# A transformer block with routed experts: the first five pairs of sequences in a written-out order per engine

**Profile.** One profiled execution on the slowest core, in us unless ns is written; L12 is line 12 of the kernel. 1 busy time (PEld: TensorE's weight loads), 2 busy tenths in 40 slices (PEclk: granted clock), 3 DMA queues, 4 the chain that ended last, 5 costly groups with the idle time before them and its releaser, 6 DMA issues.

```text
span 421.7 us, 8808 instructions
## 1 busy us (share of the span) xinstructions
PE 337.2 (80%) x2068; PEld 288.3 (68%) x2068; DVE 260.0 (62%) x1047; ACT 239.1 (57%) x559; POOL 206.7 (49%) x251
## 2 busy tenths in 40 slices
PE   5848396653988999898879959859999999994990
PEld 4736285643776877788668758748888888983870
DVE  3354664874866767686749757836766766640660
ACT  3756634321665683666456637547877787750461
POOL 0772447475256437554735664664544443341450
PEclk9996867855998999899969979989999999996996
DMA  7378200013212111111201211122111111003781
GB/s 239 109 236 278 108 27 33 19 60 82 78 41 76 33 35 57 46 30 43 60 26 40 59 49 37 57 75 81 51 48 52 41 42 45 21 18 100 227 235 38
DMA packets 31968, 31.97 MB, mean 76 GB/s; under 512 B 4769, under 2 KB 27557, under 8 KB 31920
## 3 DMA queue, kind: packets, MB, share of 16 engines
q1 hardware_dynamic: 23248, 20.78, 17.3%
q0 software_dynamic: 4320, 8.53, 6.2%
q10 hardware_dynamic: 4352, 2.10, 1.7%
HBM read 20.16 MB, written 11.68 MB: 76 GB/s over the span
## 4 chain that ended last, share of the span: by engine, by line
PE 60%; another core or an unknown queue 9%; ACT 8%; DVE 8%; issue 7%; DMA 4%; POOL 1%; ACTq 1%; SPq 0%
PE bank L542 15%; PE bank L495 6%; PE bank L528 6%; PE bank L497 6%; PE bank L496 6%; PE bank L436 3%; PE bank L452 2%; PE bank L472 2%; PE bank L550 2%; ACT xs L698 2%; DMA w_raw<-moe_rows 2%; PE bank L463 2%; PE bank L651 1%; ACT t L731 1%
## 5 line engine op out<-in xcount | busy, mean ns | idle before, releaser
L1232 POOL DMA_INDIRECT moe_rows<-ysb,xrow x71 | 70.5, 993 | 123.1 <-ACT ysb L724 118.0
L542 PE MATMUL bank<-wd,hidT 128*128 x568 | 79.9, 285 | 14.8 <-ACT t L731 13.6
L542 PEld LDWEIGHTS bank<-wd,hidT 128*128 128x128 f32 x568 | 71.8, 198 | 18.6 <-issue 18.4
L1223 POOL DMA_INDIRECT expert_rows<-rows,place x64 | 62.2, 971 | 21.9 <-issue 16.8
L495 PE MATMUL bank<-w_hi,t_hi 128*128 x142 | 65.1, 459 | 7.0 <-DVE hid L1109 3.1
L750 ACT ACTIVATE hidT<-bank 128x512 f32<-128x512 f32 x71 | 42.5, 598 | 27.7 <-remote 15.4
L496 PE MATMUL bank<-w_lo,t_hi 128*128 x142 | 57.5, 405 | 0.0
L497 PE MATMUL bank<-w_hi,t_lo 128*128 x142 | 57.5, 405 | 0.0
L1113 DVE TENSOR_TENSOR hid<-hid,bank 128x512 f32<-128x512 f32 x71 | 48.8, 687 | 6.0 <-remote 3.7
L1100 DVE CAST t_hi<-t 128x128 fp32r<-128x128 f32 x71 | 17.3, 244 | 56.8 <-ACT t L731 56.6
L1109 DVE SCALAR_TENSOR_TENSOR hid<-th,bank 128x512 f32<-128x512 f32 x71 | 48.2, 679 | 4.4 <-issue 2.8
(11 more groups left out here) (157 smaller groups left out, 590.1 us busy)
## 6 DMA issues: line engine op xcount, KB each, us to landing
xrow<-expert_rows SPq DMA_DIRECT2D x71, 66.0 KB
w_raw<-weights SPq DMA_DIRECT2D x16, 256.0 KB, 4.2
w_raw<-moe_rows SPq DMA_DIRECT2D x16, 256.0 KB, 3.9
xT<-xt SPq DMA_DIRECT2D x8, 256.0 KB, 3.8
wd<-weights SPq DMA_DIRECT2D x4, 512.0 KB, 7.5
out<-xs ACTq DMA_DIRECT2D x16, 128.0 KB, 3.4
xs<-x SPq DMA_DIRECT2D x3, 512.0 KB, 4.8
moe_rows<-ysb,xrow POOLq DMA_INDIRECT x71, 2.3
```

Of the source, the lines that this page charges most:

```text
L542: last = mm(ps_y, hidT[i % 2][:, c * P:(c + 1) * P], wd[:, bass.ds(w + c * P, P)], start=(c == 0), stop=(c == NC - 1))
L1223: G.indirect_dma_start(out=expert_rows[:, :], out_offset=bass.IndirectOffsetOnAxis(ap=place[:, i, k:k + 1], axis=0), in_=rows[:, i, k, :], ...
L1232: G.indirect_dma_start(out=moe_rows[:, :], out_offset=bass.IndirectOffsetOnAxis(ap=xrow[i % XR][:, C_DST:C_DST + 1].bitcast(I32), axis=0), ...
```

**Old kernel.**

- time, median of 3 runs (lowest to highest): 419.82 us (419.08 to 423.67)
- the profiled execution's own time: 423.54 us
- its span: 421.7 us
- mean granted TensorE clock: 0.898
- busy: PE, DVE, ACT, POOL: 337.2, 260.0, 239.1, 206.7 us

**Computes.**

```python
def attn(x, W_qkv, b_qkv, W_out, b_out):              # 16 sequences x 256 tokens, D = 128, one head
    q, k, v = split(x @ W_qkv + b_qkv, 3)
    return softmax(q @ k.T / sqrt(D)) @ v @ W_out + b_out

def ffn(x, ...):                                      # 8 experts, each 128 -> 512 -> 128
    h = x + layer_norm(x, ln1_g, ln1_b) @ attn_w.T
    t = layer_norm(h, ln2_g, ln2_b)
    top_vals, top_idx = top_k(t @ gate_w.T, 2)
    rw = softmax(top_vals)
    out = sum over the two experts e of rw[e] * (silu(t @ gate_proj[e].T) * (t @ up_proj[e].T)) @ down_proj[e].T
    return h + out

x = layernorm(x + attn(x))
x = layernorm(x + ffn(x))
```

**Modification.** The loop over pairs 1 to 4 is replaced by a list of calls on each engine, in an order of its own for each. The counts of ranks (`ps_r`, `ps_t`) of the first three pairs lie in PSUM bank 6 in place of bank 7, behind the columns of `attn_w`, and the waits of `turn_n1` and `attn_w` change with that. `context` and `residual` of the fifth pair (sequences 8 and 9), so far in chunks 40 and 44, stand in the list. The tiles begin at chunk 40 in place of 42; the loop ends two chunks sooner, while the pieces of pairs 3 to 7 keep their chunks. `places(1)`, `plan_tiles(1)` and all eight sends of pair 1 stand ahead of the work of pair 4 on their engines. On the SP queue two loads of `xT` and one of `x` move ahead of the load of the down weights.

```diff
-TILE_FROM = STEADY + 2
+TILE_FROM = STEADY
...
-        ps_r = in_nr[:, 0:GT * E].rearrange("p (t e) -> p t e", t=GT)
-        ps_t = in_nr[:, 64:64 + E]
+        in_r = lambda g: (in_nr if g >= FILL - 2 else banks[6])[:, NT * A_COLS:]
+        ps_r = lambda g: in_r(g)[:, 0:GT * E].rearrange("p (t e) -> p t e", t=GT)
+        ps_t = lambda g: in_r(g)[:, GT * E:GT * E + E]
...
             load_x(2)
+            load_xt(3)
             for i in range(12, B):
                 load_piece(i)
-            load_xt(3)
+            load_xt(4)
+            load_x(3)
             for i in range(4):
                 cs = slice(i * NW // 4, (i + 1) * NW // 4)
                 sp.dma_start(wd[:, cs], w_v[:, 2, cs]).then_inc(sm["wd_in"], 16)
-            load_xt(4)
-            load_x(3)
             sp.wait_ge(sm["fill_ready"], 3)
             sp.dma_start(expert_rows[PAD_ROW:PAD_ROW + P, :], fill[:, :]).then_inc(sm["fill_done"], 16)
             load_xt(5)
...
-            for q in range(STEADY, ALL):
+            for q in range(TILE_FROM - 2, ALL):
...
             def turn_n1(g):
-                if g >= 1:
+                if g == 0:
+                    pe.wait_ge(sm["wa_ready"], 1)
+                elif g <= FILL - 2:
+                    pe.wait_ge(sm["zb_done"], 2 * g)
+                else:
                     pe.wait_ge(sm["base_done"], g)
-                else:
-                    pe.wait_ge(sm["wa_ready"], 1)
                 for j in range(GT):
...
                 pe.wait_ge(sm["n1T_sb"], g + 1)
+                if b % 2 == 0 and 1 <= g < FILL - 2:
+                    pe.wait_ge(sm["base_done"], g)
...
                     if i == 0:
                         pe.wait_ge(sm["wlo_done"], B)
+                        pe.wait_ge(sm["pT_sb"], 2 * FILL)
+                        pe.wait_ge(sm["prob_done"], 2 * FILL * NT)
...
+                    if i == 0:
+                        pe.wait_ge(sm["y_done"], 2 * FILL * NT)
...
-                    if i >= 1:
+                    if i == 0:
+                        pe.wait_ge(sm["base_done"], FILL - 2)
+                    else:
                         pe.wait_ge(sm["t32_done"], i)
                     nc.tensor.transpose(ps_x, tn[i % 2][:, :], ident).then_inc(sm["xr_ps"], 1)
...
-                g = at(q, 8)
+                g = second(q, 8)
                 if g is not None:
                     context(2 * g + 1)
...
-                g = at(q, 4)
+                g = second(q, 4)
                 if g is not None:
                     context(2 * g)
-                g = second(q, 4)
-                if g is not None:
                     qk(2 * g + 1)
...
-            for n in range(1, FILL):
-                qk(2 * n)
-                qk(2 * n + 1)
-                if n >= 3:
-                    rank(n - 3)
-                if n >= 2:
-                    turn_n1(n - 2)
-                scores(2 * n)
-                scores(2 * n + 1)
-                if n >= 2:
-                    attn_w(2 * (n - 2))
-                    attn_w(2 * (n - 2) + 1)
-                context(2 * n - 2)
-                context(2 * n - 1)
-                turn_prob(2 * n)
-                turn_prob(2 * n + 1)
-                values(2 * n)
-                values(2 * n + 1)
-            rank(FILL - 3)
+            qk(2)
+            context(0)
+            context(1)
+            qk(3)
+            scores(2)
+            values(2)
+            values(3)
+            scores(3)
+            turn_prob(2)
+            context(2)
+            qk(4)
+            turn_n1(0)
+            turn_prob(3)
+            values(4)
+            attn_w(0)
+            attn_w(1)
+            qk(5)
+            context(3)
+            scores(4)
+            scores(5)
+            values(5)
+            turn_prob(4)
+            turn_prob(5)
+            rank(0)
+            context(4)
+            context(5)
+            turn_n1(1)
+            qk(6)
+            qk(7)
+            attn_w(2)
+            attn_w(3)
+            scores(6)
+            scores(7)
+            values(6)
+            values(7)
+            turn_prob(6)
+            turn_prob(7)
+            rank(1)
+            turn_n1(2)
+            qk(8)
+            qk(9)
+            attn_w(4)
+            attn_w(5)
+            scores(8)
+            scores(9)
+            context(6)
+            context(7)
+            turn_prob(8)
+            turn_prob(9)
+            values(8)
+            values(9)
+            context(8)
+            context(9)
+            rank(2)
...
             cast(3)
+            query_key(2)
             cast(4)
-            for n in range(1, FILL):
...
+            query_key(3)
+            cast(6)
+            cast(7)
+            softmax(2)
+            cast(8)
+            values(2)
+            values(3)
+            prob_turned(2)
+            x1(0, 0)
+            x1(0, 1)
+            x1(0, 2)
+            x1(0, 3)
+            softmax(3)
+            cast(9)
+            n1_turned(0)
+            prob_turned(3)
+            cast(10)
+            cast(11)
+            values(4)
+            query_key(4)
+            query_key(5)
+            cast(12)
+            second_copy(0)
+            cast(13)
+            cast(14)
+            cast(15)
+            softmax(4)
+            softmax(5)
+            values(5)
+            prob_turned(4)
+            gap_exp(0)
+            prob_turned(5)
+            x1(1, 0)
+            x1(1, 1)
+            x1(1, 2)
+            x1(1, 3)
+            n1_turned(1)
+            query_key(6)
+            query_key(7)
+            second_copy(1)
+            softmax(6)
+            softmax(7)
+            values(6)
+            values(7)
+            x1(2, 0)
+            x1(2, 1)
+            x1(2, 2)
+            gap_exp(1)
+            x1(2, 3)
+            prob_turned(6)
+            prob_turned(7)
+            n1_turned(2)
+            query_key(8)
+            query_key(9)
+            second_copy(2)
+            softmax(8)
+            softmax(9)
+            prob_turned(8)
+            prob_turned(9)
+            values(8)
+            values(9)
+            gap_exp(2)
+            x1(3, 0)
+            x1(3, 1)
...
-                g = at(q, 9)
+                g = second(q, 9)
                 if g is not None:
                     residual(2 * g + 1)
...
-                g = at(q, 5)
+                g = second(q, 5)
                 if g is not None:
                     residual(2 * g)
...
+            residual(0)
+            residual(1)
+            variances(0)
+            largest(2)
+            x1_scale(0)
+            largest(3)
+            residual(2)
+            hidden(0)
+            hidden(1)
+            residual(3)
+            second_variance(0)
+            variances(1)
+            largest(4)
+            largest(5)
+            logits(0)
+            choose(0)
+            x1_scale(1)
+            places(0)
+            residual(4)
+            residual(5)
+            variances(2)
+            hidden(2)
+            hidden(3)
+            largest(6)
+            second_variance(1)
+            largest(7)
+            x1_scale(2)
+            logits(1)
+            choose(1)
+            places(1)
+            plan_tiles(1)
+            hidden(4)
+            hidden(5)
+            largest(8)
+            second_variance(2)
+            largest(9)
+            residual(6)
+            residual(7)
+            variances(3)
+            logits(2)
+            choose(2)
+            x1_scale(3)
+            residual(8)
+            residual(9)
+            places(2)
+            variances(4)
...
+            split(0)
+            split(1)
+            split(2)
+            split(3)
+            split(4)
+            split(5)
+            first_root(0)
+            split(6)
+            split(7)
+            split(8)
+            split(9)
+            split(10)
+            split(11)
+            split(12)
+            second_root(0)
+            first_root(1)
+            split(13)
+            split(14)
+            split(15)
+            send_rows(0, (0, 1, 2))
+            first_root(2)
+            send_rows(0, (3,))
+            second_root(1)
+            send_rows(0, (4, 5, 6, 7))
+            send_rows(1, (0, 1, 2, 3, 4, 5, 6, 7))
+            second_root(2)
+            first_root(3)
```

More of the change, by code:

```diff
@@ L286, in turn @@
             return per * (i // n + 1)
-        PIECES = [(0, 5), (5, 12), (12, 16), (16, 16), (16, 16)]
         def at(q, r):
@@ L480, in rank @@
                     for u in range(t):
-                        mm(ps_r[:, t, :], ones[:, :], m[:, u, :], start=(u == 0), stop=False)
-                    mm(ps_r[:, t, :], tri[:, :], m[:, t, :], start=(t == 0), stop=True)
+                        mm(ps_r(g)[:, t, :], ones[:, :], m[:, u, :], start=(u == 0), stop=False)
+                    mm(ps_r(g)[:, t, :], tri[:, :], m[:, t, :], start=(t == 0), stop=True)
                 for t in range(GT):
```

(10 more changed lines are left out.)

**Estimate beforehand.** TensorE was taken to bound the kernel once the tiles run, so gains lie ahead of them: 8 us from the hole plus 5 us from closer pairs, less 1 us, make 12; 419.8 minus 12 is 408 us, between 397 and 417.

**Outcome.** Change in run time: -3.9%.

The changed kernel takes 404.35 us (402.41 to 408.13, 10 runs) beside 420.67 us (418.00 to 423.67, 10 runs) before: a ratio of 0.9614, 95% interval 0.9576 to 0.9651. The profiled execution took 405.5 us, with a span of 402.6 us and a mean clock of 0.927. The gain in the traces, 19.1 us of span, is larger than the 16.3 us of the medians, because the profiled execution of before was one of its longer ones (423.54 us).

The account below looks back on a forecast made before the run.

Parts of the forecast that it names:

- TensorE-bound once the tiles run, so that all before it shifts the end: Between 120 and 380 us TensorE is busy 236.2 of 260 us; everything behind the first expert matmul shifts with it.
- The 1 us set against the gain: In the stretch with the tiles, later pieces of pairs meet the tiles more closely, costing 1 us.
- Closer pairs, 5 us: From 45 to 84.4 us the pairs come closer together, saving a third of 39.4 minus 25.6 us, 5 us.
- The hole, 8 of 18 us: From 84.4 to 102.4 us, ahead of the tiles: pair 1's earlier plan and sends remove about 8 of 18 us.
- the first tile's way to its matmul: Way through ScalarE and VectorE to the first expert matmul, estimated at 4 us that stay.
- Two chunks fewer: Tiles start two chunks sooner and two chunks fewer are run; on the path, with no size of its own.
- A fixed order may make one late link stop TensorE: One late link stops TensorE for all five pairs; pair 2's sends and plan stall tiles: 425 us; slower over 1%: 0.06.

**Why the prediction came true in size and not in all its reasons.**

The prediction was 408 us, between 397 and 417; measured were 404.35 us. The main cause of the outcome is the written-out order of the engines. With the old loops put back and everything else left as changed, the kernel took 419.90 us, a ratio of 0.9974 (0.9931 to 1.0017) to before: without the order the rest gains nothing. By the traces the order did three things. It took the end of the pairs out of a run of twelve indirect sends, during which ScalarE and VectorE stand idle for pieces of up to 7.57 us: with the old loops and only pair 2's eight sends put three chunks later (which broke the run of twelve into four, three and five), the time fell from 419.90 to 412.52 us and the first expert matmul came at 95.4 in place of 103.4 us. From there to the changed kernel are another 8.6 us of the first expert matmul (86.8 us) and 8.2 us of time. Of the 8.6 us, 2.6 are pair 2's ranks, which come at 78.8 in place of 81.4 us (closer pairs), and 6.0 lie between the ranks and the matmul, where ScalarE no longer waits 7.09 us for the first row (early rows). The part of the sends is shown by an experiment; the split of the rest is read from one trace of each kernel, and no run separates its two parts.

In the traces the gain was 5.2 us ahead of the ranks, 13.3 behind them and 1.6 in the stretch with the tiles, less 0.9 at the end: 19.2, beside 12 predicted and 16.3 by the medians. That the time came so near owes something to luck, for a stall that the prediction had no term for went together with the waits that it had.

- *TensorE-bound once the tiles run, so that all before it shifts the end.* Right: 275.8 us from first expert matmul to last scatter before, 274.2 after, with 249 us of TensorE work in both. The 1 us set against the gain for pieces that meet the tiles more closely was not needed.
- *Closer pairs, 5 us.* Right in size: pair 2's ranks begin 5.2 us earlier (78.8 in place of 84.0 us), although the fifth pair's context now stands ahead of them. But 2.1 us of that show with the old loops too (81.9 us), and it is a net figure. With half of pair 1's sends put behind pair 3's root the ranks were another 7.4 us earlier (71.4 us), so the list packs the pairs closer than this, and loses part of it to the sends.
- *The hole, 8 of 18 us.* This term was mis-sized: from the ranks to the first expert matmul it was 21.3 us and became 8.0 us, 13.3 less. The prediction read the hole as a wait for rows that come late, and put 4 us behind it for the first tile's way to its matmul. In the trace of before the load of the rows begins 8.6 us after the ranks, and the matmul follows 12.6 us after that. The step that failed is this way, put at 4 us. About half of it was a stall during the sends, for which the sum had no term: with the old loops the way was 13.5 us, and 6.7 us once the run of sends was broken. The term came out 5.3 us short because the hole was taken as 18 us where 21.3 lie between ranks and matmul, and because the sum let 10.1 us stay (TensorE's own 6.1 and the 4) where 8.0 stayed. That late rows cost time was right, but only as one part. With pair 1's sends early in the old loops the rows were loaded at 83.3 in place of 89.9 us and the time stayed at 420.05 us, while the stall moved into the pairs (ranks at 88.4 in place of 81.9 us); with the changed kernel's last four sends of pair 1 late they were loaded 5.7 us later than in the changed kernel and the time was 402.63 us. What the trace of before did show, and the prediction passed over, was ScalarE idle for 4.9 us ahead of a copy at 91.21 us with an unnamed releaser, though TensorE had written its source by 88.9 us.
- *Two chunks fewer.* On the path, but only with the new order. Tiles back at chunk 42 gave 409.62 us, some 5 us more, with an interval (0.9617 to 0.9810) that reaches that of the changed kernel. With the old loops, tiles at chunk 40 gained nothing.
- *A fixed order may make one late link stop TensorE.* It does stop, for 3.59 and 2.90 us at 69.8 and 73.3 us, but in the shadow of the sends. Pair 2's sends and plan, now nearer to tile 8, cost nothing that shows in the length of the stretch with the tiles.

The granted clock follows the idle time in both kernels. Before, TensorE was busy 0.03 us between 82 and 83 us, and from about 83.1 to 107 us the clock was 0.50, its lower level (1.2 GHz). In the changed kernel it was busy 0.16 us between 83 and 85 us, and the clock was 0.50 from about 84.6 to 91.4 us, so the first expert matmuls still ran at the lower level; it was 0.50 from about 70.9 to 77.7 us as well, behind the idle time in pair 1's sends. The page "TensorE: Matmul & The Clock Gate" of the Trainium skill (Part 1) has the clock fall when the array idles, and these stretches agree with that.

**What to carry to other kernels.**

Where several engines idle at once though the inputs of their next instructions are ready, look at what the one busy engine does at that time before blaming the order of work. Try a pause in a long run of indirect DMAs, or another place for it, before moving loads ahead of it. And when an order is written out to bring one thing sooner, check which of two chains ends last afterwards: here rows and pairs were within a few microseconds of each other, and 5.7 us of the one traded for 7.4 us of the other changed nothing that can be measured.

**What the runs showed of the hardware.**

During runs of indirect DMAs on GpSimd's queue, each of 128 rows of 528 bytes and one every 1.27 us, VectorE and ScalarE stood idle in pieces. For those that end at 59.30, 60.77 and 71.70 us in the changed kernel, at 91.21 us before and at 99.22 us with the old loops, the traces have the inputs written 2.0 to 12.4 us before the instruction ran. The table has every idle piece of 0.8 us or more with a releaser that the profile can't name, ahead of the tiles. "Old loops" is the changed kernel with the loops of the kernel before put back. The pieces begin 1.7 to 9.5 us after the start of a run and end up to 2.5 us beyond it:

| kernel | runs of sends, us (number) | idle pieces, us |
|---|---|---|
| before | 66.16 to 76.1 (8) | none |
| before | 84.05 to 99.2 (12) | 86.3 to 101.3, longest 4.90 |
| changed | 54.97 to 59.9 (4) | 56.7 to 60.8, longest 2.59 |
| changed | 60.92 to 70.7 (8) | 66.6 to 71.7, longest 2.79 |
| changed | 82.45 to 92.8 (8) | none |
| old loops | 64.05 to 74.0 (8) | 71.9 to 75.9, longest 4.00 |
| old loops | 81.96 to 97.6 (12) | 85.9 to 99.2, longest 7.57 |
| old loops, pair 1's sends early | 65.94 to 80.9 (12) | 75.5 to 83.5, longest 7.97 |
| old loops, pair 2's sends later | 64.93 to 74.9 (8) | 73.1 to 76.7, longest 3.58 |
| old loops, pair 2's sends later | 81.49 to 86.3 (4), 87.66 to 91.2 (3) | none |
| changed, last four sends of pair 1 late | 54.70 to 59.6 (4) | 56.4 to 60.5, longest 2.59 |
| changed, last four sends of pair 1 late | 60.75 to 65.5 (4), 71.47 to 76.3 (4), 78.82 to 89.1 (8) | none |

The longest pieces stand in the runs of twelve, but there is no sharp count: some runs of four have pieces and some of eight have none. The sends themselves kept their 0.96 us. The traces show that the stall goes with the sends and moves with them; they don't show through what.

The same pieces stand in the stretch with the tiles, in both kernels, where sends of rows and of results follow each other. The longest of the changed kernel, behind seven sends from 222.50 us on:

```profile
230.40 0.96 POOL L1331 DMA_INDIRECT expert_rows<-rows,place  x1 [0.30 <-issue]
232.81 0.37 ACT L765 ACTIVATE ysb<-bank,xrow 128x128 f32<-128x128 f32 x1 [6.76 <-remote]
...
233.77 1.64 PE L548 MATMUL bank<-wd,hidT 128*128 x6 [4.34 <-ACT t L772]
```

ScalarE has 30.0 us of such pieces between 110 and 270 us; behind the last send of rows, where the results go out one send at a time, there is none of 0.8 us. TensorE stops for 4.34 us behind the longest. The change did not touch this, and what it costs over the whole stretch no run shows.

Two explanations of the stall can be looked at. One is the loading of program code. The queues between 64.5 and 72.5 us of the changed kernel, with the DMA engines' busy tenths above:

```profile
DMA  0091000045000009000008100004500000900000
...
q0 software_dynamic: 192, 0.41, 15.4%
```

No instruction queue moved anything in that stretch (in other stretches of this trace they do, with a line of their own), and the engines of the DMA are mostly idle. Nor did one move during the piece of 7.97 us with pair 1's sends early, or during that of 6.76 us above. In the 7.57 us of the old loops one packet of an instruction queue moved; but two moved between 85 and 99 us with pair 2's sends later, and no piece stands there. The page "Runtime: NRT & Kernel Launch" of the Trainium skill (Instruction fetch mechanics) has such loads mostly hidden; these three stalls, at least, aren't such loads. The other is the port that VectorE and GpSimd share. The page "SBUF — State Buffer" (Who interferes with whom) of the Trainium skill has, for some instructions of VectorE, one of these two blocked until the other's is done, and says that TensorE and ScalarE never wait; here ScalarE idled 7.57 us ahead of a plain copy out of PSUM, so the measurement asks for something else. What it is stays open.
